# Three-pass macaron layer: two V tiles moved ahead of the first q, the last group's two norms swapped, separate buffers at the last seam

### What does this kernel compute?

```python
# x: (32, 2048, 1024); every weight 1024 x 1024
x = x + 0.5 * ffn(layernorm(x))      # first pass
x = x + attn(layernorm(x))           # second pass
x = x + 0.5 * ffn(layernorm(x))      # third pass

def ffn(x):
    x_prev = x shifted by one step in time
    xr = mu_r * x + (1 - mu_r) * x_prev
    xk = mu_k * x + (1 - mu_k) * x_prev
    return sigmoid(xr @ W_r.T) * (square(relu(xk @ W_k.T)) @ W_v.T)

def attn(x):                         # 16 heads of 64, gated linear attention
    q, k, v, a = x@Wq.T, x@Wk.T, x@Wv.T, sigmoid(x@Wg.T)
    h = a_t[..., None] * h + k_t[..., None] * v_t[..., None, :]   # per time step
    y_t = q_t @ h
    return (layernorm(y) * gamma + beta) @ Wo.T
```

### Which lines change?

Two V tiles of unit 0 are issued between the first G tile and the first Q tile, and the first scan goes ahead of the memsets of the state; one of those memsets moves into the last step of the first pass. In the last group of the second pass the order of the norms is swapped: the x norm of step 32 comes in unit 2 and the y norm of group 14 in unit 3 (before: y in unit 2, x in unit 4), and the token-shift mixing of step 32 is done in units 5 to 7. In step 32 the x norm of step 33 comes ahead of the y norm of group 15. The third pass gets its own residual buffer, in place of the k weights of the attention, and the last four output tiles get four buffers of their own. The next x load in the last group comes four output tiles earlier.

The diff, with context lines and small parts left out:

```diff
         return i
-    return 2 * i - 17 if i <= 33 else i + 16
+    if i < F2:
+        return 2 * i - 17
+    return 2 * i - 18 if i <= F2 + 1 else i + 16
 def ly(a):
-    return 18 + 2 * a
+    return 18 + 2 * a if a < NG - 2 else 19 + 2 * a
+def norm_at(N):
+    a, j = N // NJ, N % NJ
+    if a == NG - 1:
+        return {2: ("x", F2), 3: ("y", a - 1)}.get(j)
+    if j == 2 and a >= 1:
+        return ("y", a - 1)
+    return ("x", A0 + a + 1) if j == 4 else None
+def xa_slot(z):
+    return z % 4 if z < NN - 4 else 4 + z % 4
...
     a, j = N // NJ, N % NJ
+    if N == 0:
+        return []
     if j < 4:
...
-    out = {("G", 0): 0}
-    n = 1
+    out = {("G", 0): 0, ("V", 0): 1, ("V", 1): 2}
+    n = 3
     for N in range(NN):
...
-    return 8 if lx(2) <= L <= lx(A0) or L > lx(F2 + 1) else 1
+    return 8 if lx(2) <= L <= lx(A0) or L >= lx(F2 + 2) else 1
...
     wo_raw = at("wo_raw", NJ * D, BF16, AW + 32 * KB)
-    xres = at("xres", NJ * TW, F32, AW + 64 * KB)
+    xres = [at("xres", NJ * TW, F32, AW + 64 * KB), at("xres2", NJ * TW, F32, AW + 48 * KB)]
...
     lam = at("lam", TW, F32, o + 20 * KB)
-    xa = [at(f"xa{s}", TW, F32, o + (22 + 2 * s) * KB) for s in range(4)]
+    xa = ([at(f"xa{s}", TW, F32, o + (22 + 2 * s) * KB) for s in range(4)]
+          + [at(f"xa{4 + s}", TW, F32, o + 2 * s * KB) for s in range(4)])
     s2 = at("s2", NJ * TW, BF16, FW)
...
     s_xo = [sem(f"x_stored_{h}") for h in range(2)]
-    s_xa = [sem(f"xa_landed_{s}") for s in range(4)]
-    s_xao = [sem(f"xa_stored_{s}") for s in range(4)]
+    s_xa = [sem(f"xa_landed_{s}") for s in range(8)]
+    s_xao = [sem(f"xa_stored_{s}") for s in range(8)]
...
+    def x2_landed(e, g):
+        for s in range(4):
+            e.wait_ge(s_xao[s], 16 * min(2 * (g + 1), 2 * NG - 1))
+            if g == NG - 1:
+                e.wait_ge(s_xao[4 + s], 16)
     with nc.Block() as block:
...
             def load(i, h):
-                e.dma_start(out=xres[:, 2048 * h:2048 * h + 2048].rearrange("p (j w) -> p j w", j=4),
+                e.dma_start(out=xres[phase(i)][:, 2048 * h:2048 * h + 2048].rearrange("p (j w) -> p j w", j=4),
                             in_=xsrc(i)[4 * h:4 * h + 4].rearrange("j p w -> p j w")).then_inc(s_xr[h], 16)
...
                     e.dma_start(out=dst[4 * h:4 * h + 4].rearrange("j p w -> p j w"),
-                                in_=xres[:, 2048 * h:2048 * h + 2048].rearrange("p (j w) -> p j w", j=4)
+                                in_=xres[phase(i)][:, 2048 * h:2048 * h + 2048].rearrange("p (j w) -> p j w", j=4)
                                 ).then_inc(s_xo[h], 16)
...
-            e.wait_ge(t_o, NN)
-            for s in range(4):
-                e.wait_ge(s_xao[s], 16 * 2)
+            e.wait_ge(t_kk, NN)
+            x2_landed(e, 0)
             for h in range(2):
...
                 if i + 1 < NSTEP:
-                    for s in range(4):
-                        e.wait_ge(s_xao[s], 16 * 2 * (i + 2 - F2))
+                    x2_landed(e, i + 1 - F2)
                 ffn(i)
...
                     if i >= F2:
-                        for s in range(4):
-                            e.wait_ge(s_xao[s], 16 * 2 * (i - F2 + 1))
+                        x2_landed(e, i - F2)
                     elif i >= A0:
...
             def xaload(z):
-                if z >= 4:
-                    e.wait_ge(s_xao[z % 4], 16 * (z // 4))
-                e.dma_start(out=xa[z % 4][:], in_=d_x1[z // NJ, z % NJ]).then_inc(s_xa[z % 4], 16)
+                s = xa_slot(z)
+                if s >= 4:
+                    e.wait_ge(t_y, NN)
+                elif z >= 4:
+                    e.wait_ge(s_xao[s], 16 * (z // 4))
+                e.dma_start(out=xa[s][:], in_=d_x1[z // NJ, z % NJ]).then_inc(s_xa[s], 16)
...
                     e.wait_ge(evA[n % 3], n // 3 + 1)
-                e.dma_start(out=d_x2[z // NJ, z % NJ], in_=xa[z % 4][:]).then_inc(s_xao[z % 4], 16)
+                e.dma_start(out=d_x2[z // NJ, z % NJ], in_=xa[xa_slot(z)][:]).then_inc(s_xao[xa_slot(z)], 16)
...
                             xaload(z + 3)
-                        if m == 5:
+                        if m == (1 if a == NG - 1 else 5):
                             xbload(A0 + a + 2)
...
                     xbload(A0 + a + 2)
-            for m in range(NJ):
-                z = NJ * (NG - 1) + m
+            for z in range(NN - 4, NN):
+                xaload(z)
+            for z in range(NN - NJ, NN):
                 xastore(z)
-                if 1 <= m < NJ - 3:
-                    xaload(z + 3)
             for i in range(F2, NSTEP - 2):
...
             proj("G", 0, "wg", t_g)
+            v_tile(0)
+            v_tile(1)
             for N in range(NN):
-                a, j = N // NJ, N % NJ
-                L = ly(a - 1) if j == 2 else lx(A0 + a + 1)
-                ln = (j == 2 and a >= 1) or j == 4
-                if ln and j == 2:
-                    ystats(a - 1)
-                elif ln:
-                    xstats(A0 + a + 1)
+                ln = norm_at(N)
+                if ln:
+                    (ystats if ln[0] == "y" else xstats)(ln[1])
+                    L = (ly if ln[0] == "y" else lx)(ln[1])
                 proj("Q", N, "wq", t_q)
...
             scores(NN - 1)
+            xstats(i + 1)
             ffn_k(i, 0)
...
             outputs(NN - 1)
+            bcast_mean(lx(i + 1))
             ffn_k(i, 2)
-            ffn_k(i, 3)
+            bcast_rstd(lx(i + 1))
+            for m in range(3, NJ):
+                ffn_k(i, m)
             ystats(NG - 1)
-            ffn_k(i, 4)
-            ffn_k(i, 5)
-            bcast_mean(ly(NG - 1))
-            ffn_k(i, 6)
-            ffn_k(i, 7)
-            bcast_rstd(ly(NG - 1))
             for m in range(NJ):
                 ffn_r(i, m)
-            xstats(i + 1)
+                if m == 1:
+                    bcast_mean(ly(NG - 1))
+                elif m == 2:
+                    bcast_rstd(ly(NG - 1))
             for m in range(NJ):
                 o_tile(NJ * (NG - 1) + m)
-                if m == 1:
-                    bcast_mean(lx(i + 1))
-                elif m == 3:
-                    bcast_rstd(lx(i + 1))
             for m in range(NJ):
...
             g_evac(0)
+            v_evac(0)
+            v_evac(1)
             for N in range(NN):
                 a, j = N // NJ, N % NJ
-                L = ly(a - 1) if j == 2 else lx(A0 + a + 1)
-                ln = (j == 2 and a >= 1) or j == 4
+                ln = norm_at(N)
                 decays(N)
...
                 if ln:
+                    L = (ly if ln[0] == "y" else lx)(ln[1])
                     ln_mean(L)
-                if ln:
                     ln_rstd(L)
...
                     y_evac(N - 2)
-                if ln and j == 2:
+                if ln and a == NG - 1:
+                    ln_nm(L, v_app, 4 * (F2 + j - 2))
+                elif ln and ln[0] == "y":
                     ln_nm(L, v_app, 4 * (A0 + a) + 4)
...
                     v_evac(extras(N)[0][1])
-                if j < 4 and a >= 1:
+                if a == NG - 1 and j % 6 < 2:
+                    for m in range(4 * (j % 6), 4 * (j % 6) + 4):
+                        squares(F2 + j // 6, m)
+                elif 1 <= a < NG - 1 and j < 4:
                     squares(A0 + a + 1, 2 * j)
...
             i = F2
-            L = ly(NG - 1)
+            L, Ly = lx(i + 1), ly(NG - 1)
+            ln_mean(L)
             relu(i, 0)
+            ln_rstd(L)
             y_evac(NN - 2)
...
             y_evac(NN - 1)
+            ln_nm(L, v_yn, 4 * (NG - 1))
             relu(i, 2)
-            relu(i, 3)
-            ln_mean(L)
-            relu(i, 4)
-            ln_rstd(L)
-            relu(i, 5)
-            ln_nm(L, v_app, 4 * (i + 1))
-            relu(i, 6)
-            relu(i, 7)
             ln_rs(L)
-            for m in range(NJ):
+            for m in range(3, NJ):
+                relu(i, m)
+            ln_mean(Ly)
+            ln_rstd(Ly)
+            sigmoid(i, 0)
+            ln_nm(Ly, v_app, 4 * (i + 2))
+            sigmoid(i, 1)
+            sigmoid(i, 2)
+            ln_rs(Ly)
+            for m in range(3, NJ):
                 sigmoid(i, m)
-                squares(i + 1, m)
-            L = lx(i + 1)
-            ln_mean(L)
-            ln_rstd(L)
-            ln_nm(L, v_yn, 4 * NG)
-            ln_rs(L)
             for j in range(NJ):
...
                 e.wait_ge(v_d, 4 * fidx(i) + j // 2 + 1)
+                if i == F2:
+                    e.wait_ge(v_hp, NN - NJ + j + 1)
                 e.scalar_tensor_tensor(bt(xk[phase(i)][:, tile(j)]), bt(dd[:, tile(j)]), muk1(j),
...
                     e.wait_ge(evF[n % 6], n // 6 + 1)
-                e.tensor_tensor(xres[:, 1024 * p:1024 * p + 1024], xres[:, 1024 * p:1024 * p + 1024], tr[:],
+                x = xres[phase(i)][:, 1024 * p:1024 * p + 1024]
+                e.tensor_tensor(x, x, tr[:],
```

(84 more changed lines are left out.)

### Where does the old version spend its time?

How to read it: one execution, slowest core, us unless ns; L and a number is a source line. 1 busy time by engine, 2 the same in 40 slices (tenths; PEclk the granted TensorE clock), 3 DMA queues, 4 the chain that set the end, 5 groups by cost and what they waited for, 6 DMA issues and landing times.

```text
span 2763.2 us, 54129 instructions; the slowest of 8 cores (2759.1 to 2763.2 us)
## 1 busy us (share of the span) xinstructions
PE 2706.4 (98%) x17580; PEld 1273.8 (46%) x17580; DVE 2089.2 (76%) x3570; ACT 1388.4 (50%) x2846; POOL 218.5 (8%) x365
## 2 busy tenths in 40 slices
PE   6999999999999999999999999999989999999999
PEld 2444444444444444444444444444444444444444
DVE  5777777777578877878877878877787777777775
ACT  3545555455454455444555544555534555455551
POOL 1000000000001101111101111101111000000000
PEclk9999999999999999999999999999999999999999
DMA  9747885675313233443223344233366444454442
GB/s 152 184 108 190 189 158 150 147 159 138 98 32 89 59 68 73 85 91 89 60 71 72 83 91 89 57 73 72 83 176 161 119 117 138 107 137 134 96 138 92
DMA packets 218412, 305.54 MB, mean 111 GB/s; under 512 B 77856, under 2 KB 127008, under 8 KB 217120
## 3 DMA queue, kind: packets, MB, share of 16 engines
q0 software_dynamic: 79632, 134.27, 25.1%
q1 hardware_dynamic: 138512, 167.81, 21.1%
HBM read 243.35 MB, written 109.05 MB: 128 GB/s over the span
## 4 chain that ended last, share of the span: by engine, by line
PE 93%; DVE 3%; DMA 2%; issue 2%; ACT 1%; DVEq 0%; POOL 0%; ACTq 0%; POOLq 0%
PE P L409 93%; DMA s_xb<-x 1%; DVE s_xk L990 0%; DMA x<-s_xa 0%; DVE s_xb L966 0%; DVE s_lam L1123 0%; DVE s_st L1167 0%; DVE s_hp L1153 0%; DVE s_xa L1201 0%; DVE s_k L1140 0%; DVE s_la L1125 0%; ACT s_s L769 0%; ACT s_xsq L713 0%; DVE s_d L984 0%; DMA s_xa<-x 0%
## 5 line engine op out<-in xcount | busy, mean ns | idle before, releaser
L409 PE MATMUL P<-s_xk,s_W_wkf 128*128 128x512 bf16 x2048 | 457.1, 382 | 12.2 <-DMA s_W_wkf<-wkf 6.1
L409 PE MATMUL P<-s_kact,s_W_wvf 128*128 128x512 bf16 x2048 | 447.6, 379 | 5.3 <-DVE s_tr L1010 4.7
L409 PE MATMUL P<-s_xr,s_W_wr 128*128 128x512 bf16 x2048 | 448.2, 379 | 0.6 <-DVE s_xr L994 0.6
L762 ACT ACTIVATE s_kr<-P 128x512 bf16<-128x512 f32 x256 | 149.4, 596 | 402.6 <-PE P L409 361.6
L1010 DVE SCALAR_TENSOR_TENSOR s_tr<-P,s_s 128x512 bf16<-128x512 f32 x256 | 176.0, 691 | 197.9 <-PE P L409 187.5
L409 PEld LDWEIGHTS P<-s_xk,s_W_wkf 128*128 128x128 bf16 x2048 | 198.9, 98 | 253.2 <-issue 19.0
L409 PEld LDWEIGHTS P<-s_kact,s_W_wvf 128*128 128x128 bf16 x2048 | 200.2, 98 | 247.3 <-issue 7.2
L409 PEld LDWEIGHTS P<-s_xr,s_W_wr 128*128 128x128 bf16 x2048 | 200.1, 98 | 242.2 <-issue 1.6
L409 PE MATMUL P<-s_xn,s_W_wk 128*128 128x512 bf16 x1024 | 243.1, 380 | 4.4 <-DVE s_k L1140 2.6
L769 ACT ACTIVATE s_s<-P 128x512 bf16<-128x512 f32 x256 | 148.6, 597 | 194.8 <-PE P L409 194.4
L409 PE MATMUL P<-s_xn,s_W_wq 128*128 128x512 bf16 x1024 | 242.2, 379 | 2.5 <-DVE s_q L1134 2.5
(11 more groups left out here) (101 smaller groups left out, 3457.1 us busy)
## 6 DMA issues: line engine op xcount, KB each, us to landing
s_xres<-x SPq DMA_DIRECT2D x64, 1024.0 KB, 8.3
s_xb<-x POOLq DMA_DIRECT2D x96, 512.0 KB, 8.5
x<-s_xres SPq DMA_DIRECT2D x32, 1024.0 KB, 6.8
s_xa<-x POOLq DMA_DIRECT2D x128, 256.0 KB, 3.8
x<-s_xa POOLq DMA_DIRECT2D x128, 256.0 KB, 3.8
o<-s_xres SPq DMA_DIRECT2D x32, 1024.0 KB, 4.8
s_W_wkf<-wkf POOLq DMA_DIRECT2D x1, 2048.0 KB, 22.6
s_W_wr<-wr POOLq DMA_DIRECT2D x1, 2048.0 KB, 34.2
```

What stands on the lines that cost most here:

```text
L409: return e.matmul(*args, skip_group_check=True, **kw)
L762: e.activation(kr[m % 2][:], P[n % 6][:, :], AF.Relu).then_inc(evF[n % 6], 1)
```

### What were the times without the change?

| what | value |
|---|---|
| time, median of 3 runs | 2766.36 us (2766.01 to 2766.84) |
| the profiled execution's own time | 2765.06 us |
| its span on the slowest core (core 4) | 2763.2 us |
| TensorE matmuls busy | 2706.4 us, 98% |
| VectorE busy | 2089.2 us, 76% |
| ScalarE busy | 1388.4 us, 50% |
| mean granted TensorE clock, core 4 | 0.996 |

### What did the forecast say?

The prediction took TensorE to bound the kernel, with only its gaps to win: 7.1 + 7.6 + about 4.5 = 19.2 us, less 2 us of new waits, so 2766.4 - 17 = 2749.4 us, 8 times in 10 between 2743 and 2757.

### What happened to the run time?

The kernel needs nearly the same time, 0.32% less.

The change makes the kernel 9 us faster, about half of what was forecast: 2757.1 to 2758.0 us against 2766.0 to 2767.3 us for the kernel before, a ratio of 0.9968 with a 95% interval of 0.9956 to 0.9980. Executions in which a die ran at a lower granted clock are left out of these times; the first profiled one was such, so the rows of after are those of core 4 in a later execution of the same kernel, and in that later batch the kernel before had cores at a mean clock of 0.986 or less in every execution and took 2784.4 us or more.

The account below looks back on a forecast made before the run.

Parts of the forecast that it names:

- The gains it counted: At the two seams between the passes: waits and slow matmuls removed, 7.1, 7.6 and about 4.5 us, 19.2 us in sum.
- 2 us of new waits: In the last group of the second pass: an allowance of 2 us set against the gains of 19.2 us.
- The rival, that VectorE had too much to do: Last group: VectorE falls behind, late q or k stall TensorE, over 20 us lost, 2770 us; slower given 0.03.
- the slow stretch: First seam, after TensorE's wait: 16 V-tile matmuls take 6.49 us against 3.62 a little later; 2.9 us to win.
- the first seam's wait of 4.2 us: First seam between passes: TensorE, out of free banks, waits 4.21 us for the first scaled q; expected to go.
- the second seam: Before the third pass: 6.1 us wait plus 1.5 us of slow matmuls go; later own buffers save about 4.5 us.
- the waits of 6.1 us for the first mixed inputs: Second seam: TensorE waits 6.1 us while VectorE finishes the third pass's first inputs; earlier work removes it.
- 2.7 us for a gate: Later in the second seam's step: TensorE waits 2.7 us; own buffers remove most of about 4.5 us, squares included.
- those for squares: Later in the second seam's step: TensorE waits 2.5 us; own buffers remove most of about 4.5 us, gate included.
- The gross sum of the prediction: Both seams: 7.1, 7.6 and about 4.5 us make 19.2 us off the path, before 2 us for new waits.
- the two dangers: Last group: eight squares in two units ahead of the row sums; y norm ending nearer its output tiles; 2 us allowed.
- its first term: First seam: TensorE's wait for the first q and the slow V matmuls go, 4.2 + 2.9 = 7.1 us.

### Why was the prediction wrong on the size?

The forecast was 17 us faster, 2749 us, and 2743 to 2757 us as its range; the kernel became 9 us faster, 2757.1 to 2758.0 us. The gains it counted came nearly in full. What failed is the step that allowed 2 us of new waits in the last group of the second pass: with the slow matmuls behind them these waits cost 9 to 11 us there, and the kernel becomes 10.3 us faster when they are taken out (2757.5 to 2747.2 us by the medians).

**Main cause.** The change moves the y norm of group 14 from unit 2 to unit 3 of the last group (a unit is one head pair of a group, eight to a group), but leaves VectorE's first y square of the last group in unit 2 (the squares of the attention's output y, which the row sums of its norm read). The squares have one buffer, and this square may not write it before the row sums of that y norm have read it. So in unit 2 VectorE stands idle for 5.36 us at one instruction of 0.42 us. The x centring and the next scan lie behind it in program order, the scan comes late, and with it ScalarE's exponentials and the variance for which TensorE then waits 4.92 us. With this one square moved behind the scan, and nothing else, the kernel took 2750.1 to 2751.1 us where the change took 2757.1 to 2758.0: 7 us, by an edit that takes no work away; TensorE's wait for the variance was gone.

**The rival, that VectorE had too much to do.** The prediction saw this danger only as load: mixing and norms pushed in between the scans. VectorE was late, but because it waited. Taking 2.5 us of its work, the x norm's scaling, out of the way of the late variance left the time where it was (2756.4 to 2758.7 us, TensorE's wait still 4.92 us), since the variance then waited 2.96 us for ScalarE, which the late scan had held up.

**The second new wait.** In unit 6 the change puts four mixings (2.73 us) ahead of the addition that frees a PSUM bank, and TensorE waits 2.03 us for that bank in unit 7. With the mixing behind the addition as well as the square moved, the kernel took 2746.5 to 2747.8 us, another 3.0 us by the medians (the mixing was not moved by itself). Here order was the matter too: the third pass's first k tile then waited at most 0.37 us for its mixed inputs.

**What the waits cost in all.** One group of matmuls of `q` with the scaled state stands in each unit on TensorE and can mark it. From unit 122 to unit 127, the units 2 and 7 of the last group, they lie this far apart:

| kernel | from | to | apart |
|---|---|---|---|
| before, core 0 | 1982.50 | 2033.75 | 51.3 us |
| the change, core 4 | 1977.89 | 2040.35 | 62.5 us |
| the change, core 6 | 1978.39 | 2038.70 | 60.3 us |
| with the square moved, core 6 | 1979.93 | 2035.05 | 55.1 us |
| with square and mixing moved, core 2 | 1980.62 | 2031.94 | 51.3 us |

So on core 4 the late variance costs 62.5 - 55.1 = 7.4 us for a wait of 4.92, and the late addition 55.1 - 51.3 = 3.8 us for a wait of 2.03; the sum is 11.2 us. The rest of each is the slow stretch: behind the first wait the granted clock was 0.50 from 1993.14 to 1998.80 us, the 1.2 GHz level, and the eight G matmuls took 3.62 us there, against 1.89 in the other units. The Trainium skill ("TensorE: Matmul & The Clock Gate", Part 1: The HAM clock gate) says that an idle TensorE drops to half its clock and has to earn it back; the trace agrees behind the longer wait. Behind the shorter wait the cores differ: on core 4 the K tile took 3.19 us at a granted clock of 0.57, on core 6 1.89 us at 1.00, behind the same 2.03 us:

```profile
2035.97 1.89 PE L434 MATMUL P<-s_xn,s_W_wk 128*128 128x512 bf16 x8 [2.03 <-DVE s_xa L1236]
```

Most of what core 6 lost less, 60.3 - 51.3 = 9.0 us in all, lies there; why the cores differ is not shown. The prediction counted the slow stretch for the waits that it removed, and not in its 2 us for the waits that the change might add.

**What was right.** Two V tiles and an early scan removed the first seam's wait of 4.2 us and its slow matmuls: with that part alone the kernel took 2759.5 to 2760.6 us, about 6 us under the 2766 to 2767 of before, where 7.1 were forecast. The slow stretch was the mis-sized part: in the kernel before the 16 V matmuls took 6.49 us on core 4, from which the 2.9 us were read, but 4.95 to 5.30 us on the seven other cores, against 3.62 at full speed. The waits in units 4 to 7 of the first group stayed at 5.9 us and took nothing back. At the second seam the waits of 6.1 us for the first mixed inputs and 2.7 us for a gate are gone, and those for squares fell from 2.5 to 0.7 us. The gross sum of the prediction was 19.2 us; with square and mixing moved the kernel is 0.7% under the one before, 2766.3 - 2747.2 = 19.1 us by the medians. That the two agree so closely is partly luck, since the first seam gave less than forecast and the second therefore more. Of the two dangers for which the prediction allowed its 2 us, the eight squares in two units ahead of the row sums cost TensorE one wait of 0.23 us in the last group, and the y norm that ends nearer its output tiles cost none: both new waits came from elsewhere.

### What carries over to other kernels?

When an operation moves later in program order, go through everything that may not start before it, the writers of the buffers that it reads first of all: their waits move with it, and on an engine that works in order each holds up all that stands behind it. The trace of the kernel before shows no such wait, since there it was met 7 us ahead; it stands in the code, in the semaphore that the later reader raises. And put work that frees a bank ahead of work that only prepares for later, when both are ready.

### What was not expected of the hardware?

A wait of TensorE cost more than its own length, and the same wait did not cost the same on every core. 4.92 us of idle time lengthened the last group by 7.4 us on core 4, with matmuls at half the clock behind it (3.62 us for eight against 1.89). 2.03 us of it cost 3.8 us on core 4, where the K tile behind it took 3.19 us; on cores 6 and 7 of the same execution the same tile took 1.89 us behind the same wait, at the full clock. So a single core's slow stretch, as the prediction read it for its first term, is a poor measure of what a gap costs. And one instruction of 0.42 us in the wrong place was worth 7 us, though its engine was idle a quarter of the time: 76% of the span was busy.
